# Global attention: inverse of the sums on ScalarE, weighted values and row scores ahead of a chunk's service

### What is the reference?

```python
def layer(x):                                   # x: 4 sequences of 1024 rows of 128
    x = x + 0.5 * ffn(layernorm(x))             # two layers of local attention and a gated MLP
    x = x + attention(layernorm(x))
    return x + 0.5 * ffn(layernorm(x))

def attention(X):                               # 16 heads of 64
    Q, K, V = split(X @ W_qkv + b_qkv)
    scores = Q @ K.T / sqrt(64) + alibi         # causal: -inf above the diagonal
    weights = exp(scores - max(scores)) / sum(exp(scores - max(scores)))
    return (weights @ V) @ W_out + b_out
```

### What does the change do?

TensorE's order within a chunk becomes: scores, the first of two row-score steps if there are two, weighted values, service, last row-score step. The inverse of the sums is made on ScalarE as exp(-ln(sum)); VectorE's reciprocal is gone, and a new semaphore, ars_done, tells VectorE that the inverse is there, while arc_done, which frees the bank of the sums, is now raised by the logarithm.

```diff
@@ -686,11 +686,11 @@
                                 scores(it, q, c + 1, j)
                             elif not last:
                                 scores(it + 1, 1 - q, 0, j)
-                        service(c)
                         steps = [] if last else AT.get(c, [])
                         if len(steps) > 1:
                             row_scores(it + 1, 1 - q, steps[0])
                         weighted(it, q, c)
+                        service(c)
                         if steps:
                             row_scores(it + 1, 1 - q, steps[-1])
 
@@ -895,6 +895,13 @@
                         last = fn(aqm[q][j][D:AUG, half(b)], psum[D:AUG, bank, :], ACT.Copy)
                     last.then_inc(arow_done, 1)
 
+                def inverse_sums(it, b):
+                    act.wait_ge(asum_done[b], it + 1)
+                    act.wait_ge(aon_done[b], it)
+                    fn(rsum[:, b, :], psum[:, b, :], ACT.Ln).then_inc(arc_done, 1)
+                    act.wait_ge(arc_done, it * 2 + b + 1)
+                    fn(rsum[:, b, :], rsum[:, b, :], ACT.Exp, scale=-1.0).then_inc(ars_done, 1)
+
                 def weights(it, q, c, j, cols, first=False):
                     b, kb, q0 = CHUNKS[c]
                     qn = (b + 1) * HALF - q0
@@ -922,6 +929,10 @@
                                 keys(it + 1, 1 - q, (0, 1, 0, 1)[c], c // 2, (1, 0, 0, 1)[c])
                             if c == 7:
                                 maxima(it + 1, 1 - q, 0, 1)
+                        if c == 1 and not first:
+                            inverse_sums(it - 1, 1)
+                        if c == 6:
+                            inverse_sums(it, 0)
 
                 it = s * APAIRS
                 for b in range(2):
@@ -937,6 +948,7 @@
                         pair(s * APAIRS + p * 2 + (1 + i), 1 - i, (half_pairs + p) * 16 + (32 if i == 0 else 32))
                 it = s * APAIRS + (APAIRS - 1)
                 pair(it, 1, None, last=True)
+                inverse_sums(it, 1)
 
             nc.scalar.preload_act_table_set(LN_EXP)
             for l in range(LAYERS):
@@ -1204,9 +1216,7 @@
                         tt(mz[:, 4:8, D:D + 2], parts[:, :, 0, :], parts[:, :, 1, :], ALU.max).then_inc(amaxn_done, 1)
 
                 def normalised_outputs(it, b):
-                    dve.wait_ge(asum_done[b], it + 1)
-                    nc.vector.reciprocal(rsum[:, b, :], psum[:, b, :]).then_inc(arc_done, 1)
-                    dve.wait_ge(arc_done, it * 2 + b + 1)
+                    dve.wait_ge(ars_done, it * 2 + b + 1)
                     dve.wait_ge(apv_done, it * NCH + (4 if b == 0 else NCH))
                     dve.wait_ge(awo_done, it * 2)
                     tt(ot[:, half(b)], psum[:, 6 + b, :], rsum[:, b, :], ALU.mult).then_inc(aon_done[b], 1)
```

More of the change, by code:

```diff
@@ L156, in program @@
         (aqk_done, aqh_done, akh_done, alo_done, aqm_done, av_done, avcopy_done, asmax_done, amax_done, amaxn_done, arowt_done,
-         arow_done, apv_done, arc_done, awo_done, abias_done, att_done) = map(sem, (
+         arow_done, apv_done, arc_done, awo_done, abias_done, att_done, ars_done) = map(sem, (
              "aqk_done", "aqh_done", "akh_done", "alo_done", "aqm_done", "av_done", "avcopy_done", "asmax_done",
              "amax_done", "amaxn_done", "arowt_done", "arow_done", "apv_done", "arc_done", "awo_done", "abias_done",
-             "att_done"))
+             "att_done", "ars_done"))
         ast_done, ap_done, acc_done, asum_done, aon_done = (
```

### Where does the old version spend its time?

How to read it: one execution, slowest core, us unless ns; L and a number is a source line. 1 busy time by engine, 2 the same in 40 slices (tenths; PEclk the granted TensorE clock), 3 DMA queues, 4 the chain that set the end, 5 groups by cost and what they waited for, 6 DMA issues and landing times.

```text
span 3529.9 us, 58413 instructions
## 1 busy us (share of the span) xinstructions
PE 2947.6 (84%) x19008; PEld 1724.8 (49%) x19136; DVE 2259.2 (64%) x4371; ACT 1932.2 (55%) x4909; POOL 1224.9 (35%) x1228
## 2 busy tenths in 40 slices
PE   6887888889888788888988778888898877888888
PEld 4553444466555344345655434444565643444455
DVE  7655666576666566656666556665667655666566
ACT  5663454467666344446766544445666644544566
POOL 3322433433331244343343124434334303443432
PEclk8997998899899799989989979988998987998999
DMA  2001001000000000100000010000000001010000
GB/s 97 1 1 30 20 31 29 2 1 1 29 1 1 31 21 29 30 1 1 1 29 1 3 31 31 24 24 1 1 1 29 1 2 32 31 31 16 2 1 7
DMA packets 41277, 58.28 MB, mean 17 GB/s; under 512 B 9168, under 2 KB 30288, under 8 KB 40784
## 3 DMA queue, kind: packets, MB, share of 16 engines
q1 hardware_dynamic: 41040, 55.21, 5.0%
HBM read 53.09 MB, written 2.10 MB: 16 GB/s over the span
## 4 chain that ended last, share of the span: by engine, by line
PE 53%; DVE 22%; ACT 14%; issue 9%; POOL 1%; DVEq 1%; SPq 0%; DMA 0%; ACTq 0%; POOLq 0%
DVE rstd L1208 5%; DVE lsq L1195 5%; ACT psum L814 5%; PE psum L582 4%; PE psum L440 4%; PE psum L610 4%; PE psum L631 4%; PE psum L407 4%; PE psum L612 3%; PE psum L481 3%; PE psum L422 2%; PE psum L491 2%; PE psum L380 2%; PE psum L482 2%; PE psum L354 2%
## 5 line engine op out<-in xcount | busy, mean ns | idle before, releaser
L908 ACT ACTIVATE aprobs<-psum,acol 128x512 f32<-128x512 f32 (+3 forms) x768 | 408.5, 577 | 654.9 <-PE psum L615 360.9
L309 POOL TENSOR_TENSOR acc<-acc,aprobs 128x512 f32<-128x512 f32 (+3 forms) x512 | 448.5, 898 | 401.4 <-ACT aprobs L908 401.4
L1195 DVE CUSTOM_DVE_ANT_0 lsq<-psum,arow 128x512 f32<-128x512 f32 (+3 forms) x768 | 396.7, 554 | 286.1 <-PE psum L586 190.1
L269 POOL TENSOR_TENSOR rot<-rot,tsin 128x512 f32<-128x512 f32 x256 | 327.5, 1280 | 659.2 <-DVE tsin L1012 659.2
L814 ACT ACTIVATE psum<-psum,negm 128x128 f32<-128x128 f32 x1024 | 354.8, 360 | 84.9 <-DVE negm L1023 84.3
L582 PE MATMUL psum<-akk,aqq 64*128 64x512 f32 (+3 forms) x768 | 192.9, 499 | 228.2 <-DVE mz L1195 145.4
L278 POOL TENSOR_TENSOR rot<-rot,rn 128x512 f32<-128x512 f32 x256 | 267.8, 1067 | 246.1 <-ACT rn L799 245.7
L631 PE MATMUL psum<-aprobs,v 128*64 128x512 f32 (+3 forms) x1536 | 348.6, 534 | 0.0
L610 PE MATMUL psum<-aqq,akk 128*128 128x512 f32 (+3 forms) x768 | 339.3, 442 | 5.0 <-ACT aqm L895 5.0
L582 PEld LDWEIGHTS psum<-akk,aqq 64*128 64x128 f32 x768 | 81.0, 208 | 478.5 <-DVE mz L1195 213.5
L440 PE MATMUL psum<-pt,vw 64*128 64x128 f32 x2048 | 281.1, 283 | 21.8 <-ACT pt L819 21.8
(11 more groups left out here) (131 smaller groups left out, 6279.2 us busy)
## 6 DMA issues: line engine op xcount, KB each, us to landing
arow<-a_rows SPq DMA_DIRECT2D x64, 512.0 KB, 4.7
awq<-a_proj SPq DMA_DIRECT2D x64, 64.5 KB, 1.8
xn<-xt SPq DMA_DIRECT2D x5, 512.0 KB, 3.3
tab<-tables SPq DMA_DIRECT2D x2, 1024.0 KB, 8.8
awv<-a_val SPq DMA_DIRECT2D x32, 64.0 KB, 3.8
abv<-a_bv SPq DMA_DIRECT2D x32, 64.0 KB, 3.8
awo<-a_out SPq DMA_DIRECT2D x32, 64.0 KB, 1.8
out<-x SPq DMA_DIRECT2D x4, 512.0 KB, 2.7
```

What stands on the lines that cost most here:

```text
L269: nc.gpsimd.tensor_tensor(r, r, tsin[:, i, :], ALU.add).then_inc((addq_done, addk_done)[i], 1)
L309: nc.gpsimd.tensor_tensor(to, to, new, ALU.add).then_inc(acc_done[j], 1)
L908: fn(aprobs[:, c % 3, j, 0:qn], psum[:, 4 + j, 0:qn], ACT.Exp, bias=acol[:, q, j, kb:kb + 1], scale=D ** -0.5).then_inc(ap_done[j], 1)
L1195: last = nc.vector.tensor_tensor_reduce(junk[:, j, 0:kn], psum[:, 2 + j, 0:kn], arow[:, j, k:k + kn], 1.0, -3e38, ALU.add, ALU.max, accum_ ...
```

### What were the times without the change?

| what | value |
|---|---|
| median of 3 runs | 3535.7 us (3513.85 to 3540.45) |
| the profiled execution | 3531.67 us |
| its span | 3529.9 us |
| TensorE matmul busy | 2947.6 us (84%) |
| VectorE busy | 2259.2 us (64%) |
| ScalarE busy | 1932.2 us (55%) |
| GpSimd busy | 1224.9 us (35%) |

### What was expected?

Alternating TensorE and VectorE turns over two banks were taken to bound global attention. Over 28 pairs +56 us, sequence ends -12 us: 3535.7 + 44, about 3580 us, range 3500 to 3640.

### Faster or slower?

The kernel now needs 2.0% more time.

| | before | after |
|---|---|---|
| median of 4 runs | 3532.73 us (3513.85 to 3540.45) | 3599.46 us (3593.32 to 3608.3) |
| ratio after / before | | 1.0199, 95% interval 1.0152 to 1.0245 |
| span of the profiled execution | 3529.9 us | 3599.1 us |

The change makes the kernel 66.7 us slower by the medians, a ratio of 1.0199. The page of the kernel after shows the odd thing at once: VectorE has 217 us less work, and yet the time grew. These are its first lines and three of its costliest groups; columns are busy time and mean of one, then the idle time just before them and what ended most of it.

A forecast was written before the change was run, and what follows sets the result against it.

The forecast's parts named there:

- Turns between TensorE and VectorE over two banks set the pace, ScalarE has slack: Global attention: next row scores wait for VectorE's maximum, so delays to either engine's half count; ScalarE has slack in most chunks.
- The inverse falls from 3.35 us to some 1.3 us, and chunk 1 gains about 2 us: ScalarE's logarithm and exponential, about 0.6 us each, replace VectorE's reciprocal; chunk 1's multiplication could start about 2 us earlier.
- Chunk 3 eats that and 0.5 us more: Late projection idles VectorE about 0.6 + 0.7 + 1.1 us, eating chunk 1's 2 us and about 0.5 us more.
- Chunk 4 loses about 2 us: Output projection, needed before VectorE's maximum, falls behind row scores and weighted values; next row scores slip about 2 us.
- Chunk 5 loses 0.1 to 0.4 us: Chunk 5 of each pair preparing a following one: a small loss of 0.1 to 0.4 us from the new order.
- Chunks 8 and 9: Late chunks of each pair preparing a following one: a loss of 0.1 to 0.4 us each from the new order.
- Chunk 6: Cheaper inverse there, but its sums come 1.1 us later, behind weighted values; about 0.8 us of gain left.
- Net +2 us for each of 28 pairs: Pairs preparing a following one: gross gain near 3 us, gross loss near 5 us, together about +56 us.
- The ends of the sequences: Last pair of each of 4 sequences lacks such turns and gains some 3 us from cheap inverses: -12 us.
- if the queues overlap well and chunks 3 and 4 lose only 1 us together: Strongest opposite case: 2 us a pair is kept, ending near 3470 us; faster by over 1% got chance 0.18.

### Why was the prediction right in direction and range, and too small?

The main cause: in chunk 3 and chunk 4 the new order makes TensorE issue a projection and an output last that VectorE's unchanged program wants first. VectorE waits with a finished bank of row scores in front of it, TensorE cannot make the next ones, and its clock drops behind the gap. With TensorE's service put back in front in these two chunks alone the kernel took 3431.8 us instead of 3599.5; with TensorE left as changed and only VectorE's order moved to match, 3446.8 us. That cost outweighs a real gain: the inverse on ScalarE with TensorE's old order took 3397.6 us, 127 us under the 3524.7 measured beside it. The new order with the reciprocal left on VectorE took 3809.2 us.

The steps of the prediction:

- *Turns between TensorE and VectorE over two banks set the pace, ScalarE has slack.* Right. ScalarE got 71 us more to do (1932.2 to 2003.0 us busy), and the kernel with the inverse on ScalarE and nothing else changed is the fastest of all, 3397.6 us.
- *The inverse falls from 3.35 us to some 1.3 us, and chunk 1 gains about 2 us.* Right: 0.60 and 0.63 us are the medians of the two activations, and the first maximum came 2.3 us earlier in its pair. The Trainium skill, "ScalarE: Activation LUTs", section on table sets, says that logarithm and exponential share one set, so that a switch between them needs no load; the traces agree, with 65 table loads in both.
- *Chunk 3 eats that and 0.5 us more, since the projection stands behind row scores and weighted values.* Right: the 2.3 us gained are a loss of 0.2 one maximum later. In the profiled pair VectorE idled 2.54 us for the projection, where 2.4 had been summed.
- *Chunk 4 loses about 2 us, since the output projection is behind row scores and weighted values.* The mechanism is right, the size was 2.8 us; VectorE's waits for outputs went from 77.5 to 225.1 us in all. From the third to the fifth row maximum of a pair (mean of the pairs 2 to 7) TensorE's idle time grew from 0.5 to 2.1 us, and its time at half clock from 2.7 to 5.4.
- *Chunk 5 loses 0.1 to 0.4 us.* This is the term that was most mis-sized: it lost 1.6 us. TensorE was not idle in it, before or after, but at half clock for 3.3 us a pair where it had been so for none; in the profiled pair its weighted values took 1.86 us where they took 1.08. Chunks 8 and 9 lost 0.3 us together, as forecast. Chunk 6 gained 1.3 us and not 0.8, which gives a little back.
- *Net +2 us for each of 28 pairs.* It was +3.6 us for 24 of them and +2.2 for the first of each sequence, +94.6 us instead of +56. The ends of the sequences gained 10.5 us, near the 12 forecast. So attention grew by 84.8 us where 44 had been forecast. That the whole came as near as it did, 3599 us against 3580, is in part luck: the code outside attention, the same in both kernels, was 15.6 us shorter in the profiled execution, which is scatter.
- *Else, if the queues overlap well and chunks 3 and 4 lose only 1 us together, near 3470 us.* They do not, with VectorE's program as it was; once VectorE's order was matched the time was 3446.8 us. The 2 us a pair kept in that alternative also left out the 0.1 to 0.4 us each that the forecast itself puts on chunks 5, 8 and 9.

The sum took each matmul at the duration that it had before. That is what failed. Between the kernel before and after, TensorE's idle time in the 28 pairs grew by only 10.7 us and its busy time, for the same matmuls, by 83.9 us. The clock records say why, for the most part: 258.2 us at 1.2 GHz before, 400.5 after; the rest is at 2.4 GHz. Against the inverse alone the order adds 86.7 us of idle time and 120.3 us of longer matmuls, with 253.3 us more at half clock. The Trainium skill, "TensorE: Matmul & The Clock Gate", section "Terms", puts the penalty at the throttled time times the missing share of the clock; as an estimate that is 253.3 x 0.5 = 127 us here, and the 120.3 us measured agree. No run held the clock up through the gaps, so what the waits alone would have cost is not shown by a run.

A wait could only cost so much because VectorE does its instructions strictly in the order of its program: in the profiled pair it stood idle 4.82 us in chunk 4, for the last 3.2 of them with row scores ready. The Trainium skill says the same of VectorE's queue in that page, in the part on the clock gate ("strict FIFO").

### What carries over to other kernels?

When one engine's order is changed, write beside it the order in which each engine it feeds consumes the results; a producer's work moved behind something else is a stall wherever the consumer's program still wants it first, and moving the consumer's instruction may cost nothing. Judge two edits in one diff apart: here one gained 127 us and the other, on top of it, cost 202. And a gap on TensorE can cost more than its own length, by matmuls at half clock behind it.

### What did the runs show of the hardware that was not expected?

- The slow clock more than doubled the price of the waits: 86.7 us more idle time came with 120.3 us of longer matmuls. It does not lie only where the gap is: in the profiled pair the matmuls of chunk 5 were slow (1.86 us for weighted values), behind the gap of chunk 4. Not every gap does this: before the change TensorE was idle 1.3 us a pair between the seventh and the eighth row maximum, and at half clock for only 0.4 us a pair behind it.
- The losses do not add: putting TensorE's service back in front in chunk 3 alone gave 46.9 us, in chunk 4 alone 93.0, in both 167.7. With chunk 3 repaired alone, chunk 5 was at half clock for 4.6 us a pair instead of 3.3, so the gap that was left cost more.
- VectorE's reciprocal of 128x512 takes 3.35 us from PSUM, five times a multiplication of that shape (0.69 us), while a logarithm and an exponential on ScalarE take 0.60 and 0.63 us.
